# Expert stage of a gated two-layer block: first tables from six chunks' counts, 17 early tiles and 23 late ones

### Which function is being tuned?

```python
x = x + tanh(g_xattn[0]) * L0_xattn(layernorm(x), ctx, ...)     # 16 heads
xf = layernorm(x)                                               # 8192 x 128
probs = softmax(xf @ router_w.T)                                # 8 experts
topk_probs, topk_idx = top_k(probs, 2)
topk_probs = topk_probs / sum(topk_probs)
h = gelu_tanh(einsum('nc,ech->neh', xf, w_fc) + b_fc)           # 512 hidden
out = einsum('neh,ehc->nec', h, w_proj) + b_proj
y = einsum('nec,ne->nc', out, combine)                          # two experts of each token
x = x + tanh(g_ffn[0]) * y
x = x + tanh(g_xattn[1]) * L1_xattn(layernorm(x), ctx, ...)
x = x + tanh(g_ffn[1]) * L1_ffn(layernorm(x))                   # quantised
```

### Which lines change?

The early tables are made one chunk (8 token tiles of attention) later and cover 17 tiles. 23 late tiles follow: seven triples of full, full, half, and two more halves, so that tiles 37, 38 and 39 are all halves. The number of tiles (40), of halves (9) and of spare tiles (8) is as before. SyncE loads the weights of tile 0 ahead of the wait for the scattered rows. `FIRST_CHUNK_END`, which is `EARLY + 3 * (EXPERTS - 1)`, goes from 34 to 38 with `EARLY`. The table entries of the two last halves are written on their own. The early look-up works in one buffer where it had two, and has its own row of numbers.

```diff
@@ -49,14 +49,15 @@
 TURN_AT, LOGITS_AT, COUNTS_AT = 144, 144 + XW, 144 + XW + 64
 NR = RT // P
 ROWS, SETS, YRING = 6, 3, 8
-EARLY_CHUNKS = 5
+EARLY_CHUNKS = 6
 EARLY = (2 * EARLY_CHUNKS * CT * P - EXPERTS * (RT - 1) + RT - 1) // RT
-LATE_TRIPLES = 9
-LATE_FULL = 2 * LATE_TRIPLES
-LATE = LATE_FULL + LATE_TRIPLES
+TRIPLES = 7
+HALVES = 9
+LATE_FULL = 2 * TRIPLES
+LATE = LATE_FULL + HALVES
 ETILES = EARLY + LATE
 IDLE_FULL = EARLY + LATE_FULL - (2 * NTOK // HALF_RT - EXPERTS) // 2
-SPARE = IDLE_FULL + (LATE_TRIPLES + 1) // 2
+SPARE = IDLE_FULL + (HALVES + 1) // 2
 PADDED = EXPERTS + SPARE
 TAIL = TILES
 ONE_BANK = 10
...
@@ -69,7 +70,7 @@
 def row_parts(n):
-    return NR // 2 if n >= EARLY and (n - EARLY) % 3 == 2 else NR
+    return NR // 2 if n >= EARLY and ((n - EARLY) % 3 == 2 or n - EARLY >= 3 * TRIPLES) else NR
 def row_parts_before(n):
...
@@ -151,19 +152,20 @@
     row_at, odd_at, odd_end = (bias_rows[0:1, 48 + (CLASSES + 1) * n:48 + (CLASSES + 1) * n + CLASSES + 1] for n in range(3))
     small = bias_rest[0:1]
     halves, odd, gone = (small[:, EXPERTS * n:EXPERTS * n + EXPERTS] for n in range(3))
-    over = small[:, 24:24 + LATE_TRIPLES]
+    over = small[:, 24:24 + HALVES]
     half_num, half_turn, idle_row, is_extra = (
-        small[:, 50 + LATE_TRIPLES * n:50 + LATE_TRIPLES * (n + 1)] for n in range(4))
+        small[:, 50 + HALVES * n:50 + HALVES * (n + 1)] for n in range(4))
     half_slots, half_less = (
-        small[:, 86 + 2 * LATE_TRIPLES * n:86 + 2 * LATE_TRIPLES * (n + 1)].rearrange("p (w j) -> p w j", w=2) for n in range(2))
+        small[:, 86 + 2 * HALVES * n:86 + 2 * HALVES * (n + 1)].rearrange("p (w j) -> p w j", w=2) for n in range(2))
     extras = small[:, 122:123]
     tnum, trow, texp = (sb(f"r_{n}", [P, LATE], F32) for n in ("tnum", "trow", "texp"))
     late_full, late_half = ([x[0:1, at] for x in (trow, texp)] for at in (slice(0, LATE_FULL), slice(LATE_FULL, LATE)))
-    early_past, early_jump = (
-        sb(f"r_{n}", [1, EARLY, CLASSES], F32) for n in ("past", "jump"))
+    both_past = sb("r_past", [1, 2 * HALVES, CLASSES], F32)
+    early_past = both_past[:, 0:EARLY]
+    early_num = sb("r_early_num", [1, EARLY], F32)
     past, jump = (v[0:1].rearrange("p q t b -> p (q t b)")[:, 0:LATE * CLASSES].rearrange("p (n e) -> p n e", e=CLASSES)
                   for v in vals)
-    half_past, half_jump = (x[:, 0:LATE_TRIPLES] for x in (early_past, early_jump))
+    half_past, half_jump = both_past[:, 0:HALVES], both_past[:, HALVES:]
     pad = sb("r_pad", [P, EXPERTS, RT // P, RW], F32)
     spare = sb("r_spare", [P, SPARE, RT // P, RW - DM], F32)
...
@@ -382,13 +384,16 @@
         sp.wait_ge(tables_ready, 2)
         sp.wait_ge(weights_out, 16 * EXPERTS)
-        for c in range(EARLY_CHUNKS - RING, EARLY_CHUNKS):
-            sp.wait_ge(sent[c % RING], rows_sent(c))
         sp.wait_ge(s_ps, 2 * SUPERS)
         for n in range(SETS):
-            load_rows(n)
+            if n:
+                load_rows(n)
             load_up(n)
             load_down(n)
+            if n == 0:
+                for c in range(EARLY_CHUNKS - RING, EARLY_CHUNKS):
+                    sp.wait_ge(sent[c % RING], rows_sent(c))
+                load_rows(n)
             if n == 0:
                 store_keys(SUPERS - 1)
             if n == 1:
...
@@ -407,7 +412,7 @@
             if n + 1 < EARLY:
                 load_up(n + 1)
             load_down(n)
-        sp.wait_ge(tables_ready, 6)
+        sp.wait_ge(tables_ready, 8)
         sp.wait_ge(padded, 16 * (2 * SPARE + EXPERTS))
         for c in range(NCH - RING, NCH):
             sp.wait_ge(sent[c % RING], rows_sent(c))
...
@@ -1453,13 +1460,13 @@
             return x[:, 1:].unsqueeze(1).broadcast_to([1, n, CLASSES])
         def early_look_up():
-            rows_at, experts, least = trow[0:1, 0:EARLY], texp[0:1, 0:EARLY], texp[0:1, EARLY:2 * EARLY]
-            numbers = tnum[0:1, 0:EARLY]
-            then(dve.tensor_tensor(early_past[:], numbers.unsqueeze(2).broadcast_to([1, EARLY, CLASSES]),
+            rows_at, experts, least = trow[0:1, 0:EARLY], texp[0:1, 0:EARLY], early_past[:, :, 0]
+            numbers = early_num[:]
+            then(dve.tensor_tensor(early_past, numbers.unsqueeze(2).broadcast_to([1, EARLY, CLASSES]),
                                    beside_classes(tile_end, EARLY), ALU.is_ge))
-            then(dve.tensor_tensor(early_jump[:], early_past[:], skip.unsqueeze(1).broadcast_to([1, EARLY, CLASSES]), ALU.mult))
-            then(dve.tensor_reduce(experts, early_past[:], AX_X, ALU.add))
-            then(dve.tensor_reduce(rows_at, early_jump[:], AX_X, ALU.add))
+            then(dve.tensor_reduce(experts, early_past, AX_X, ALU.add))
+            then(dve.tensor_tensor(early_past, early_past, skip.unsqueeze(1).broadcast_to([1, EARLY, CLASSES]), ALU.mult))
+            then(dve.tensor_reduce(rows_at, early_past, AX_X, ALU.add))
             then(dve.scalar_tensor_tensor(out=rows_at, in0=numbers, scalar=float(RT), in1=rows_at,
                                           op0=ALU.mult, op1=ALU.add))
             then(dve.tensor_scalar(least, experts, float(EXPERTS), -float(EXPERTS), ALU.is_ge, ALU.mult))
...
@@ -1577,11 +1584,14 @@
                 beside(dve.tensor_tensor(half_slots[:, 1], half_slots[:, 1], over, ALU.add))
             if turn == 4:
                 for what in range(2):
-                    slots = tables[0:1, what, EARLY:].rearrange("p (g i) -> p g i", i=3)[:, :, 0:2]
+                    slots = late_slots(what)[:, :, 0:2]
                     dve.tensor_copy(slots, late_full[what].rearrange("p (g i) -> p g i", i=2)).then_inc(tables_ready, 1)
                 second = late_half[0][:, 1:].rearrange("p (g i) -> p g i", i=2)[:, :, 1]
                 beside(dve.tensor_scalar(second, second, float(HALF_RT), None, ALU.add))
                 beside(dve.tensor_scalar(half_slots[:, 1], half_slots[:, 1], EXPERTS - 1.0, None, ALU.min))
+
+        def late_slots(what):
+            return tables[0:1, what, EARLY:EARLY + 3 * TRIPLES].rearrange("p (g i) -> p g i", i=3)
         def half_tables(turn):
             settled()
...
@@ -1591,8 +1601,9 @@
                 if turn == 1:
                     beside(dve.tensor_tensor(half_less[:, what], half_less[:, what], is_extra[:], ALU.mult))
                 if turn == 2:
-                    slots = tables[0:1, what, EARLY:].rearrange("p (g i) -> p g i", i=3)[:, :, 2]
-                    dve.tensor_tensor(slots, half_less[:, what], half_slots[:, what], ALU.add).then_inc(tables_ready, 1)
+                    for slots, at in ((late_slots(what)[:, :, 2], slice(0, TRIPLES)),
+                                      (tables[0:1, what, EARLY + 3 * TRIPLES:ETILES], slice(TRIPLES, HALVES))):
+                        dve.tensor_tensor(slots, half_less[:, what, at], half_slots[:, what, at], ALU.add).then_inc(tables_ready, 1)
         def spreads(m):
             dve.wait_ge(stats2, QUAD * m + QUAD)
```

More of the change, by code:

```diff
@@ L224, in layer0_and_experts @@
     FIRST_OPS, SECOND_OPS, CHOSEN_AT, PLACE_OPS, GATE_OPS = 5, 9, 8, 7, 4
-    CONSTS = 15
+    CONSTS = 16
     ctx_view = d["ctx_1024"].rearrange("(a b) s c -> (b s) a c", b=2)
@@ L519, in routing_consts @@
                           allow_small_or_imprecise_dtypes=True).then_inc(consts, 1)
-                pool.memset(tnum[:, LATE_FULL:LATE_FULL + 1], LATE_FULL + LATE_TRIPLES // 2).then_inc(consts, 1)
-                pool.iota(tnum[:, LATE_FULL + 1:LATE], pattern=[[-1, LATE_TRIPLES // 2], [0, 2]],
-                          base=LATE_FULL + LATE_TRIPLES // 2 - 1, channel_multiplier=0,
+                pool.iota(early_num[:], pattern=[[1, EARLY]], base=0, channel_multiplier=0,
                           allow_small_or_imprecise_dtypes=True).then_inc(consts, 1)
-                pool.iota(half_num[:], pattern=[[1, LATE_TRIPLES]], base=0, channel_multiplier=0,
+                pool.memset(tnum[:, LATE_FULL:LATE_FULL + 1], LATE_FULL + HALVES // 2).then_inc(consts, 1)
+                pool.iota(tnum[:, LATE_FULL + 1:LATE], pattern=[[-1, HALVES // 2], [0, 2]],
+                          base=LATE_FULL + HALVES // 2 - 1, channel_multiplier=0,
                           allow_small_or_imprecise_dtypes=True).then_inc(consts, 1)
-                pool.iota(half_turn[:], pattern=[[-1, LATE_TRIPLES]], base=2 * LATE_FULL + LATE_TRIPLES - 1,
+                pool.iota(half_num[:], pattern=[[1, HALVES]], base=0, channel_multiplier=0,
+                          allow_small_or_imprecise_dtypes=True).then_inc(consts, 1)
+                pool.iota(half_turn[:], pattern=[[-1, HALVES]], base=2 * LATE_FULL + HALVES - 1,
                           channel_multiplier=0, allow_small_or_imprecise_dtypes=True).then_inc(consts, 1)
-                pool.iota(idle_row[:], pattern=[[HALF_RT, LATE_TRIPLES]], base=IDLE_FULL * RT, channel_multiplier=0,
+                pool.iota(idle_row[:], pattern=[[HALF_RT, HALVES]], base=IDLE_FULL * RT, channel_multiplier=0,
```

(6 more changed lines are left out.)

### What did one profiled run look like?

The page is one execution under the profiler, slowest core; times in us unless marked ns, Lnnn a source line. Parts: engine busy times, 40 slices in busy tenths (PEclk is TensorE's granted clock), DMA queues, the critical chain, the costliest instruction groups (busy, mean ns, idle before and its releaser), DMA issues. The chain is left out here.

```text
span 881.7 us, 19709 instructions
## 1 busy us (share of the span) xinstructions
PE 708.1 (80%) x6550; PEld 550.0 (62%) x6550; DVE 710.4 (81%) x1855; ACT 566.2 (64%) x1172; POOL 585.0 (66%) x570
## 2 busy tenths in 40 slices
PE   6998999999998998699369978988984789476435
PEld 3776777777776776577247767877872567233134
DVE  4999988888888998489166757767876899889988
ACT  4666566767676664576046656666766787488756
POOL 4675588888887788677746544656555898188810
PEclk9999899999999999899769989999996999755759
DMA  8414532323232222757348778878775933000005
GB/s 241 137 38 141 109 129 66 134 68 131 96 104 80 91 97 103 256 169 227 115 144 266 225 205 252 253 249 256 232 235 174 353 98 108 15 1 0 1 24 169
DMA packets 95430, 127.69 MB, mean 145 GB/s; under 512 B 20529, under 2 KB 65153, under 8 KB 94305
## 3 DMA queue, kind: packets, MB, share of 16 engines
q1 hardware_dynamic: 85760, 108.00, 40.0%
q0 software_dynamic: 8672, 17.99, 5.9%
q10 hardware_dynamic: 896, 0.43, 0.2%
HBM read 82.76 MB, written 43.53 MB: 143 GB/s over the span
## 5 line engine op out<-in xcount | busy, mean ns | idle before, releaser
L590 POOL DMA_INDIRECT m_results<-a_probs,e_to x142 | 146.9, 1035 | 106.6 <-ACT a_probs L827 59.4
L614 POOL TENSOR_TENSOR a_probs<-a_probs,a_top 128x1024 f32<-128x1024 f32 x64 | 122.0, 1906 | 57.0 <-DVE a_top L1682 56.0
L805 ACT ACTIVATE room<-a_ps_s,e_bias 128x512 f32<-128x512 f32 (+1 forms) x160 | 102.0, 652 | 85.8 <-PE a_ps_s L1111 54.8
L571 POOL DMA_INDIRECT m_tokens_to<-r_rows,r_place x128 | 133.9, 1046 | 32.3 <-issue 32.1
L1702 DVE CAST e_hp<-room 128x512 fp32r<-128x512 f32 (+1 forms) x160 | 67.8, 424 | 78.7 <-remote 32.2
L722 ACT ACTIVATE a_probs_t<-a_ps_pt 128x512 f32<-128x512 f32 x128 | 69.8, 592 | 84.5 <-PE a_ps_pt L1011 84.1
L1704 DVE TENSOR_TENSOR e_hp<-room,e_hp 128x512 fp32r<-128x512 f32 (+1 forms) x160 | 102.8, 643 | 5.5
L1634 DVE TENSOR_TENSOR a_probs<-a_ps_s,a_mask 128x1024 f32<-128x1024 f32 x64 | 77.9, 1217 | 13.4 <-PE a_ps_s L892 7.5
L995 PEld LDWEIGHTS a_ps_o<-a_vals,a_probs_t 128*64 128x64 f32 x2048 | 69.3, 140 | 30.0 <-issue 29.0
L995 PE MATMUL a_ps_o<-a_vals,a_probs_t 128*64 128x18 f32 x2048 | 77.2, 214 | 8.2 <-issue 7.0
L1682 DVE TENSOR_REDUCE a_top<-a_probs 128x16 f32<-128x1024 f32 x64 | 77.2, 1206 | 0.1
(11 more groups left out here) (422 smaller groups left out, 1901.6 us busy)
## 6 DMA issues: line engine op xcount, KB each, us to landing
e_weights<-m_weights_to SPq DMA_DIRECT2D x80, 512.0 KB
m_weights_to<-r_parts SPq DMA_DIRECT2D x8, 1024.0 KB
room<-m_tokens_to SPq DMA_DIRECT2D x31, 264.0 KB
c_two<-m_results SPq DMA_DIRECT2D x3, 1536.0 KB, 10.8
a_ctx_in<-in_ctx_dram SPq DMA_DIRECT2D x17, 256.0 KB, 2.8
m_keys_t<-n_keys SPq DMA_DIRECT2D x16, 256.0 KB
m_values<-n_values SPq DMA_DIRECT2D x16, 256.0 KB
out_dram<-x_all SPq DMA_DIRECT2D x15, 256.0 KB, 2.4
```

The costliest lines, as they stand in the source:

```text
L571: pool.indirect_dma_start(tokens_to, bass.IndirectOffsetOnAxis(ap=place[:, k, q:q + 1], axis=0), rows[:, c % RING, q % CT, k, :], None).th ...
L590: pool.indirect_dma_start(results, bass.IndirectOffsetOnAxis(ap=to[:, v, r:r + 1], axis=0), y[:, v, r], None).then_inc(returned[v], 16)
L614: pool.tensor_tensor(probs[:, j], probs[:, j], top[:, j].unsqueeze(2).broadcast_to([P, HEADS, SEQ]), ALU.subtract).then_inc(shifted, 1)
L805: act.activation(h[:, c, at], ps_h[c][:, at], ACT.Gelu_apprx_tanh, bias=bias[:, n % ROWS, c:c + 1]).then_inc(h_sb, 1)
```

### What were the times without the change?

| what | value |
| --- | --- |
| time, median of three runs | 817.15 us |
| span of the profiled execution | 881.7 us |
| attention of layer 0 | to about 365 us of the span |
| experts, with the preparation of layer 1 | about 361 to 675 us |
| row load of tile 0 issued | 351.31 us |
| row load of the first late tile (13) issued | 479.48 us |
| POOL's last scatter of results ends, next load issued | 671.62 us, 673.20 us |
| layer 1 | from about 677 us |
| PE, DVE busy | 80%, 81% |
| ACT, POOL busy | 64%, 66% |

### What did the forecast say?

The prediction took the work as unchanged, with only the expert stage's start, end and place of the halves moving. 817 + 4 (start) + 4 (end) - 3 (back) = 822, shaded to 820.5 us, range 809 to 829.

### Faster or slower?

Change in run time: +1.0%.

The changed kernel takes 827.76 us (median of 18 runs) against 819.73 us for the kernel before on the same chips (18 runs). The ratio is 1.0105, 95% interval 1.0082 to 1.0128: about 8.6 us slower by the ratio. The profiled execution of the changed kernel has a span of 827.3 us.

The account below looks back on a forecast made before the run.

Parts of the forecast that it names:

- both delays: Start and end of the expert stage: later row loads and later result loads, a term of +4 us each.
- a better order of tiles: Last expert tiles as halves: few weight loads to wait for, two POOL scatters after the last gating; about 3 us back.
- the base: The time of the kernel before from which the sum started, 817 us.
- The clearly slower case: Whole kernel: later start and later end count in full, nothing comes back, 827 us; slower by over 1% had chance 0.22.
- The end's delay: End of the experts: first 1024 tokens' loads wait for tile 37, not 33; first sums start near 669.4, +4 us.
- The slack behind the sums: Chain from the first sums to ScalarE's normalising: about 2 to 3 us of the later sums was slack.
- The start's delay: Start of the experts: tile 0's row load waits for chunk 5's last scatter, transposes come near 365, +4 us.
- The wait ahead of the late tiles: Boundary to the late tiles: no wait there is long enough to pay, so no term.
- The way to a faster time: Experts, 419 to 450 us: four more early tiles spare a stall, 806 us; faster by over 1% had chance 0.22.

### Why the prediction had both delays right and its number too low

**The main cause is the later wait for the first 1024 tokens' results.** The loads of these results wait for the tiles below `FIRST_CHUNK_END`. That constant is computed from the number of early tiles, so going from 13 to 17 moved it from 34 to 38, of 40 tiles. The changed kernel takes 827.76 us against 819.73 us; with the constant put back to 34 and nothing else it took 819.75 us, ratio 0.9999 to the kernel before, and the kernel before with the constant set to 38 took 826.58 us, ratio 1.0085. The three pairs of kernels that differ only in this wait give 8.7, 5.4 and 7.0 us (ratio differences 0.0106, 0.0066 and 0.0085 of 820 us), each good to about 2.7 us; their mean is 7.0 us.

**The forecast.** It added up 817 us, 4 for a later start, 4 for a later end and took off 3 for a better order of tiles. It said 820.5 us, range 809 to 829, with 0.56 on a difference within 1% and 0.22 on slower by more. 827.76 us lies in the range, near its upper end. The ratio 1.0105 is in the outcome that had 0.22, but so near its edge that the interval, 1.0082 to 1.0128, does not tell the two outcomes apart. Some 2.6 us of the miss in microseconds is the base, which was 817.15 us in three runs and 819.73 us in 18. The clearly slower case was put at 827 us, with both delays in full and nothing back; its own terms give 817 + 4 + 4 = 825 us, so the measured 827.76 us does not speak for that figure.

**The end's delay was predicted and put at 4 us: the mechanism held, the size did not.** The "last gating" is ScalarE's multiplication of the last expert tile by its gates; behind it the first 1024 tokens' results are summed and normalised for layer 1. The end's term was mis-sized in two of its parts. The forecast had tile 37's results returned about 1 us before the last gating ends. POOL, which scatters them, was behind: from 587.88 to 605.67 it issued 14 scatters in a row, a new one each 1.26 to 1.39 us. The two for tile 37 are these, in the changed kernel's timeline:

```profile
598.41 0.95 POOL L597 DMA_INDIRECT m_results<-a_probs,e_to  x1 [0.31 <-issue]
599.66 0.96 POOL L597 DMA_INDIRECT m_results<-a_probs,e_to  x1 [0.30 <-issue]
```

The second ends at 600.62, 0.6 us after the last gating, and SyncE's load follows at 601.98. So the sums start 6.5 us after the last gating, not 4. The trace of the kernel before had shown that backlog: its last scatter ended 6.2 us after its last gating (671.62 against 665.38).

The slack behind the sums was put at 2 to 3 us. They moved by 9.4 us against the last gating, and layer 1's start by 8.0 us, so 1.4 us were absorbed on balance. In the kernel before VectorE had `w_inv`, the inverse scales of weights that are quantised there, ready at 665.68, and ScalarE started on it at 666.80, behind its table load; that was 1.1 us. VectorE had idled 0.9 us more on the way to it, waiting for TensorE, and behind it 0.6 us were lost again. `w_inv` is not computed from the loaded results. In the program VectorE's first sum stands ahead of it, so in the changed kernel ScalarE waited 7.29 us for it too. Whether computing it first would shorten the end was not tried, as the normalising behind it needs the sums in any case.

The Trainium skill, in "DMA: Bandwidth & Descriptors", section "Anatomy of one DMA — SWDGE (gpsimd) path", puts a fixed 2 us or so on a DMA that POOL issues, most of it the receipt of the last write. This trace has 1.4 us between the end of POOL's issuing instruction for tile 37's last scatter and the load that waits for it, which is less than the page's figure, though that also counts the setup. The two 512 KB loads behind it, issued together, landed after 4.5 and 5.7 us, against 4.7 us in the forecast.

**The start's delay was predicted at 4 us and is there.** The forecast was that 17 early tiles need rows whose scatter ends one microsecond before TensorE wants tile 0 (359.98 against 360.94 in the kernel before), so that TensorE waits for the load behind it. In the changed kernel it was 2.1 us from the end of that scatter to the load (353.75 to 355.87) and 3.2 us from the load to TensorE's start (359.06), where the forecast had 1.6 and 2.8. Its transposes of tile 0 come 4.4 us later against attention than in the kernel before, with 3.19 us of waiting for the row load, and 2.8 us later than in the kernel before with the late wait alone; its first gating comes 3.9 us later than in that one (26.3 against 22.4 us after POOL starts its subtraction for attention's last tile). With the wait for the sixth chunk moved behind tile 2's loads, the kernel took 823.19 us in place of 827.76; with the late wait back as well, 818.14 in place of 819.75. By ratios that is 5.2 and 2.0 us, each within 2.7 us, and the second alone is not clear of nothing. Their mean is 3.6 us, so the term of 4 us stands, though its size is known only to about 2 us. In the traces layer 1 starts some 3.5 and 1.6 us earlier, against attention's end, with that wait moved. The forecast took off 1.5 us because the delay might fall into an idle stretch of TensorE; the runs are too coarse to show such a saving.

**About 3 us were to come back, and about 2 us did.** With both waits taken back the kernel took 818.14 us, ratio 0.9975 (0.9952 to 0.9997), 2.0 us faster than the kernel before. That is what the number of early tiles and the place of the halves give, with tile 0's weights still loaded first. One reason given for it was wrong: that POOL would have only two scatters left after the last gating. In the changed kernel one is under way then and four follow, to 605.67, 5.6 us after it; in the kernel before it was 6.2 us. Counted from that same subtraction, the last gating ends at 243.0 and 244.4 us in the two kernels with the start's wait taken back, and at 245.2 in the kernel before with the late wait. That would put the gain inside the expert tiles, but the first two differ by 1.4 us between themselves, so single traces do not show it. What gives it was not isolated, and the other reason named, fewer waits for weights at the end, was not tested: from 540 us to the last gating TensorE waits for no load in either kernel that has the late wait.

**The wait ahead of the late tiles pays nothing, as predicted.** SyncE's queue waited 3.4 us there for the padding rows, and TensorE 1.9 us for tile 17's rows, in the changed kernel from 400 to 500 us; with 13 early tiles and the late wait alone SyncE waited 2.5 us and TensorE again 1.9 us:

```profile
SPq L360 <- DMA m_tokens_to<-r_pad: 3.4, 1, 3.4
...
PE a_ps L1138 <- DMA room<-m_tokens_to: 1.9, 1, 1.9
```

(The columns are us in total, times, longest.) The change moves this wait by four tiles and does not remove it.

**The way to a faster time, a stall at 420 to 450 us that more early tiles would spare, most likely is not in the timed runs.** The kernel before with only the late wait altered has TensorE busy for 28.10 of those 30 us, in an execution of 820.1 us, as long as the timed ones. The stall stands in a profile of 881.7 us, 62 us above the timed median. The prediction was right not to count on it.

The sum with the measured terms: 7.0 (end) + 3.6 (start) - 2.0 (order) = 8.6 us, and 0.0105 of 820 us is 8.6 us. That it closes is no further proof: the start's term, the order's, and two of the three pairs behind the end's come from the same four kernels, and such differences add up to the whole by themselves. What stands apart from them is the late wait alone in the kernel before, 7.0 us.

### What carries over to other kernels?

When a change alters a count, list every constant derived from it, and look at what else waits on them: here the number of early tiles also set a guard for the next stage's first loads, and that guard alone cost 7.0 of the change's 8.6 us. (With the guard at 34 the results were loaded in time on this input; whether 34 suffices for every routing of tokens was not shown.) A wait moved towards the end of a stage is priced by the queue that serves it: count the scatters that stand ahead of the one waited for, and not the time at which its data is computed. And before reading a gap in a trace as something to win, compare the profiled span with the timed one.

### What did the runs show that was not expected?

TensorE runs at the lower clock for longer in the two kernels in which it waits for tile 0's rows. In the changed kernel its granted clock is 0.50, the 1.2 GHz level, over 353 to 356 us, after 1.65 of the 3 us before were idle, and again 0.50 over 363 to 366 us, with the wait in between. Of the windows below, two are of the changed kernel and the third is of the kernel with both waits taken back (columns: length, busy us of PE, PEld, DVE, ACT, POOL, granted clock, DMA share, GB/s):

```profile
353.00:356.00 3.00, 2.87 (x18) 2.43 (x16) 0.75 (x3) 0.69 (x2) 2.81 (x3) 0.50 0.13 45
...
363.00:366.00 3.00, 3.00 (x20) 2.56 (x18) 1.52 (x9) 0.32 (x1) 0.46 (x2) 0.50 0.93 333
```

```profile
359.00:363.00 4.00, 3.88 (x24) 2.94 (x22) 2.13 (x11) 2.65 (x5) 3.19 (x5) 1.00 0.94 298
```

From tile 0's transposes to tile 1's it is 6.3 us at the lower clock (359.06 to 365.40) and 4.6 us at the full one (355.49 to 360.09). The kernel with only the late wait taken back has the low clock too (0.50 from 354 to 367 us). But a low stretch near here is no mark of that wait: the kernel before with only the late wait altered does not wait for tile 0's rows and has 0.50 from 349 to 355 us, and the two kernels with the start's wait taken back have it later and more briefly (from 364 to 366 us, and from 367 to 369). In the changed kernel the fall begins ahead of the wait, so the wait did not start it. What sets the place and the length of these stretches was not settled.
